# Last short attention: latent rows made ahead of the scores and normalised by ScalarE

## What was changed

The projection to the latent rows (`latent`) is issued ahead of the scores of the group in front, where it came after them, so their mean and variance (VectorE) come ahead of the maxima. Its weights are centred once, on VectorE at the stage's start, so that each latent row has mean zero; the normalisation is then one scaling, done by ScalarE (L499's VectorE operation is gone). The normalisation and the transpose of the latent rows come ahead of `shift0`, the subtraction of the maxima, where the transpose came after `shift1`. ScalarE now has the normalisation, the copy of the attention rows and the copy of the latent rows ahead of its first exponential.

```diff
+        w_lat0 = sb("w_lat0", [P, 64]) if latent else None
+        lat_sum = sb("lat_sum", [P, 2]) if latent else None
...
             yield "bias", front, f
+            yield "latent", back, b + 1
             yield "scores", front, f
-            yield "latent", back, b + 1
             yield "stats", front, f + 1
+            yield "norm_latent", back, b + 1
             yield "turn_att", back, b
-            yield "norm_latent", back, b + 1
+            yield "turn_latent", back, b + 1
             yield "shift0", front, f
             yield "out", back, b
             yield "shift1", front, f
-            yield "turn_latent", back, b + 1
...
 (ScalarE)
+                def normalise_latent(i, g):
+                    if latent:
+                        act.wait_ge(lat_rstd, i * GROUPS + g + 1)
+                        if i == 0 and g == 0:
+                            act.wait_ge(lat_zeroed, SLOTS)
+                        for s in slots_of(g):
+                            nc.scalar.activation(lat[s][:, 0:64], ps[s][:, 1, 3 * P:3 * P + 64], ACT.Identity,
+                                                 scale=lat_r[g][:, s % GS:s % GS + 1]).then_inc(lat_ready, 1)
...
 (VectorE)
                 def normalise(i, g):
+                    center_weights(i, g)
                     dve.wait_ge(rstd_ready, i * GROUPS + g + 1)
...
-                def normalise_latent(i, g):
-                    if latent:
-                        dve.wait_ge(lat_rstd, i * GROUPS + g + 1)
...
-                            nc.vector.tensor_scalar(lat[s][:, 0:64], ps[s][:, 1, 3 * P:3 * P + 64], lat_mv[g][:, at, 0:1],
-                                                    lat_r[g][:, at:at + 1], ALU.subtract, ALU.mult).then_inc(lat_ready, 1)
+                def center_weights(i, g):
+                    if latent and i == 0 and g == 0:
+                        dve.wait_ge(weights_loaded, 16 * len(loads))
+                        nc.vector.tensor_reduce(lat_sum[:, 0:1], w_lat[:], AX.X, ALU.add).then_inc(lat_summed, 1)
+                        dve.wait_ge(lat_summed, 1)
+                        nc.vector.tensor_scalar(lat_sum[:, 1:2], lat_sum[:, 0:1], 1.0 / 64, 0.0, ALU.mult, ALU.add).then_inc(lat_summed, 1)
+                        dve.wait_ge(lat_summed, 2)
+                        nc.vector.tensor_tensor(w_lat0[:], w_lat[:], lat_sum[:, 1:2].broadcast_to([P, 64]),
+                                                ALU.subtract).then_inc(w_lat_ready, 1)
...
 (TensorE)
                 def project_latent(i, g):
                     if latent:
+                        if i == 0 and g == 0:
+                            pe.wait_ge(w_lat_ready, 1)
...
-                            nc.tensor.matmul(ps[s][:, 1, 3 * P:3 * P + 64], hT[s][:, :, 0].rearrange("p b k -> p (b k)"), w_lat[:], start=True, stop=True).then_inc(lat_in_psum, 1)
+                            nc.tensor.matmul(ps[s][:, 1, 3 * P:3 * P + 64], hT[s][:, :, 0].rearrange("p b k -> p (b k)"), w_lat0[:], start=True, stop=True).then_inc(lat_in_psum, 1)
```

More of the change, by code:

```diff
@@ L163, in attention_phase @@
         kept = sem("kept")
+        lat_summed = sem("lat_summed")
+        w_lat_ready = sem("w_lat_ready")
         lat_in_psum = sem("lat_in_psum")
@@ L437, in copy_att @@
                         nc.scalar.activation(attT[s][:], ps[s][:, 0, 2 * P:3 * P], ACT.Copy).then_inc(attT_ready, 1)
-                in_order({"turn": copy_turned, "split": copy_qk, "turn_latent": copy_latent, "shift0": lambda i, g: exponential(i, g * GS),
+                in_order({"turn": copy_turned, "split": copy_qk, "norm_latent": normalise_latent, "turn_latent": copy_latent, "shift0": lambda i, g: exponential(i, g * GS),
                           "shift1": lambda i, g: exponential(i, g * GS + 1),
@@ L554, in finish @@
                             nc.vector.tensor_tensor(y_a[s][:], ps[s][:, 0, 0:P], x_kept[s][:], ALU.add).then_inc(out_ready, 1)
-                in_order({"stats": stats, "normalise": normalise, "latent": latent_stats, "norm_latent": normalise_latent,
+                in_order({"stats": stats, "normalise": normalise, "latent": latent_stats,
                           "split": split_qkv, "scores": maxima, "weigh": divide, "out": finish})
```

## The program it belongs to

```python
def mla_attention(x, Wq, Wdkv, Wuk, Wuv, Wo, ln_g, ln_b):
    b, t, _ = x.shape
    q = (x @ Wq.T).reshape(b, t, N_HEADS, HEAD_DIM).transpose(0, 2, 1, 3)
    latent = layernorm(x @ Wdkv.T, ln_g, ln_b)
    k = (latent @ Wuk.T).reshape(b, t, N_HEADS, HEAD_DIM).transpose(0, 2, 1, 3)
    v = (latent @ Wuv.T).reshape(b, t, N_HEADS, HEAD_DIM).transpose(0, 2, 1, 3)
    q = apply_rope(q)
    k = apply_rope(k)
    scores = jnp.einsum('bhqd,bhkd->bhqk', q, k) / np.sqrt(HEAD_DIM)
    causal = jnp.tril(jnp.ones((t, t), dtype=bool))
    scores = jnp.where(causal, scores, -jnp.inf)
    attn = jax.nn.softmax(scores, axis=-1)
    out = jnp.einsum('bhqk,bhkd->bhqd', attn, v).transpose(0, 2, 1, 3).reshape(b, t, D_MODEL)
    return out @ Wo.T
...
x = x + mla_attention(rmsnorm(x, norm1_w), ...)
```

## The kernel as it stood

| what | value |
|---|---|
| time, median of 3 runs | 1789.0 us (1786.06 to 1789.18) |
| profiled execution | 1785.96 us, span 1784.2 us |
| TensorE granted clock, mean | 0.942 |
| PE matmul busy, whole span | 1579.6 us (89%) |
| DVE / ACT / POOL busy, whole span | 1158.5 (65%) / 963.2 (54%) / 605.5 (34%) us |
| first transpose of `ffn1a`, after its weights have landed | 1510.06 us |
| idle of POOL before the latent variance (L345), in the stage | 41.4 us in 7 waits |
| idle of PEld before the latent transpose (L586), from VectorE's L499 | 12.7 us in 8 waits |
| idle of ACT before the copy of the latent rows (L420) | 10.6 us in 8 waits |

### Profiler output for the unedited kernel

One profiled execution on the slowest core, in us unless ns is written; L12 is line 12 of the kernel. 1 busy time (PEld: TensorE's weight loads), 2 busy tenths in 40 slices (PEclk: granted clock), 3 DMA queues, 4 the chain that ended last, 5 costly groups with the idle time before them and its releaser, 6 DMA issues. The chain is left out here.

```text
span 1784.2 us, 47628 instructions
## 1 busy us (share of the span) xinstructions
PE 1579.6 (89%) x16887; PEld 1256.2 (70%) x16902; DVE 1158.5 (65%) x2787; ACT 963.2 (54%) x1860; POOL 605.5 (34%) x613
## 2 busy tenths in 40 slices
PE   7956568699679999999999999999996996887998
PEld 5632356376448888888888888888885674665667
DVE  5644857365367778777777877877773774775444
ACT  4433045334247777777777777777774332443342
POOL 3321056212264433433443443443440442431000
PEclk9977789899889999999999999999998997998899
DMA  2110011200315445445445445544542001001100
GB/s 47 28 53 6 21 37 38 80 22 26 111 49 126 125 124 130 124 125 128 124 125 136 118 124 130 124 124 123 129 103 55 17 18 41 22 26 34 67 23 18
DMA packets 101945, 137.45 MB, mean 77 GB/s; under 512 B 27480, under 2 KB 71769, under 8 KB 101342
## 3 DMA queue, kind: packets, MB, share of 16 engines
q1 hardware_dynamic: 97094, 133.42, 29.2%
q10 hardware_dynamic: 4760, 2.80, 0.5%
HBM read 46.97 MB, written 10.49 MB: 32 GB/s over the span
## 5 line engine op out<-in xcount | busy, mean ns | idle before, releaser
L1864 DVE TENSOR_REDUCE xattn_part_max<-xattn_ring 128x1 f32<-128x400 f32 (+1 forms) x1024 | 518.4, 568 | 178.6 <-PE xattn_ring L1985 170.5
L1775 ACT ACTIVATE xattn_expo<-xattn_ps_b 128x512 f32<-128x512 f32 (+1 forms) x832 | 442.9, 603 | 105.1 <-PE xattn_ps_b L2008 102.5
L2008 PE MATMUL xattn_ps_b<-xattn_q_block,xattn_k_block 104*128 104x256 f32 (+1 forms) x1664 | 343.1, 300 | 2.2 <-DVE xattn_q_block L1876 1.5
L1985 PE MATMUL xattn_ring<-xattn_k_hi,xattn_q_bd_r 128*128 128x400 f32 (+1 forms) x1024 | 321.7, 375 | 9.2 <-DVE xattn_part_max L1864 8.2
L2008 PEld LDWEIGHTS xattn_ps_b<-xattn_q_block,xattn_k_block 104*128 104x128 f32 (+1 forms) x1664 | 279.5, 185 | 42.2 <-issue 18.3
L1682 POOL TENSOR_TENSOR xattn_k_lo<-xattn_k_full,xattn_k_hi 128x400 fp32r<-128x400 f32 (+1 forms) x128 | 133.9, 1046 | 474.3 <-ACT xattn_k_full L1747 469.5
L2023 PE MATMUL xattn_ps_o<-xattn_expo,xattn_v 128*32 128x128 f32 x6656 | 208.3, 274 | 0.0
L1985 PEld LDWEIGHTS xattn_ring<-xattn_k_hi,xattn_q_bd_r 128*128 128x128 f32 x1024 | 171.6, 190 | 31.2 <-issue 15.9
L2023 PEld LDWEIGHTS xattn_ps_o<-xattn_expo,xattn_v 128*32 128x32 f32 x6656 | 173.9, 110 | 26.4 <-issue 21.8
L1973 PE MATMUL xattn_ring<-xattn_w_kv,xattn_c 128*128 128x128 f32 (+1 forms) x832 | 115.2, 277 | 0.0
L1973 PEld LDWEIGHTS xattn_ring<-xattn_w_kv,xattn_c 128*128 128x128 f32 (+1 forms) x832 | 106.2, 190 | 11.4 <-issue 1.5
(11 more groups left out here) (415 smaller groups left out, 2593.9 us busy)
## 6 DMA issues: line engine op xcount, KB each, us to landing
xattn_k_block<-xattn_k_hi SPq DMA_DIRECT2D x256, 100.1 KB, 2.2
xattn_c<-ctxT SPq DMA_DIRECT2D x32, 800.5 KB, 4.1
xattn_k_block<-xattn_k_hi SPq DMA_DIRECT2D x256, 100.0 KB, 2.2
xattn_k_block<-xattn_k_lo SPq DMA_DIRECT2D x128, 100.1 KB, 2.2
xattn_k_block<-xattn_k_lo SPq DMA_DIRECT2D x128, 100.0 KB, 2.2
ffn0m_w<-moe_w SPq DMA_DIRECT2D x2, 1024.0 KB, 6.1
ffn1m_w<-moe_w SPq DMA_DIRECT2D x2, 1024.0 KB, 6.1
xattn_x<-x SPq DMA_DIRECT2D x16, 64.0 KB, 2.0
```

The lines of the kernel that those rows point to most:

```text
L1775: nc.scalar.activation(expo[n % EXPOS][0:kn, half * 512:half * 512 + 512], ps_b[0:kn, h % SCORES], ACT.Exp).then_inc(exp_ready, 1)
L1864: nc.vector.tensor_reduce(part_max[:, j, c:c + 1], src[:, 0:CK[c][1]], AX.X, ALU.max).then_inc(first_max, 1)
L1985: nc.tensor.matmul(dst[:, 0:w], q_bd_r[par][:, j * Q:(j + 1) * Q], k_hi[:, a:a + w], start=True, stop=True).then_inc(first_in_psum, 1)
L2008: m = nc.tensor.matmul(ps_b[0:kn, h % SCORES, blk % 2 * BC:(blk % 2 + 1) * BC], k_block[par][:, blk, k0:k0 + kn], q_block[par][:, blk * BC ...
```

## A guess before measuring

It took the seventh stage's 14.82 us half rounds, each ended by the latent chain, as the bound. Six halves at some 0.8 us, about 5 us, less the start gave about 4 us of 1789: 1785.0 us, range 1780 to 1789.

## On the chip

The edit saved 0.96% of the run time.

| | before | after |
|---|---|---|
| median time, 7 runs each | 1789.0 us (1783.38 to 1792.02) | 1769.52 us (1766.97 to 1778.06) |
| ratio | | 0.9904 (95% interval 0.989 to 0.9919), about 17 us less |
| profiled execution, span | 1784.2 us | 1776.3 us |
| the seventh stage, from its weights landing to the first transposes of the next stage | 142.76 us | 128.56 us |
| that first transpose to the end of the span | 131.38 us | 131.35 us |

The stage itself gave 14.20 us; what follows it kept its length. What precedes it is the same program in both kernels and still differs between executions: in the six traces of this study the stage's weights land between 1507.5 and 1516.4 us. The span of one profiled execution is therefore a poor measure here, and the stage is measured by itself.

A forecast was written before the change was run, and what follows sets the result against it.

The forecast's parts named there:

- a later start: Start of the seventh stage: VectorE centres weights before normalising both tiles, about 1.5 us less what later waits take up.
- the clock: TensorE's granted clock in the half rounds: no term in the sum, lower in more halves only in the slower case.
- the price of the chain: End of each half round: latent chain taken ahead, some 0.8 us saved a half, about 5 us over six halves.
- the sum for VectorE: VectorE up to its first output row in a half: 0.50 + 0.60 - 0.66 = 0.44 us sooner.
- its way to a slower time: Half rounds: lower clock more often, later shifts and exponentials; each half loses half a microsecond, 1793 us; chance of slower 0.06.
- The exponentials come later on ScalarE: ScalarE in each half: exponentials later, but the transposes needing them follow a whole projection later; no cost in the sum.

## Review

### Why the prediction was wrong

**The direction was right and the size was not.** Forecast was 1785.0 us (1780 to 1789), 4 us less than before: six half rounds (a half round is one turn of the loop, with one group of two tiles in front and the other at the back) at 0.8 us each, less about 1 us for a later start. Measured were 1769.5 us against 1789.0, a ratio of 0.9904. In the trace the stage went from 142.76 to 128.56 us, 14.20 us less. The main cause is that the latent chain (statistics, power, normalisation, transpose and copy of the latent rows) no longer stands between the maxima and the next projection: the half rounds got shorter at the same clock, from 14.82 to 13.41 us, and TensorE kept its full clock in all of them. The trace of the kernel before with unused products in TensorE's waits (stage 136.71 us, all halves at the full clock) divides the sum. 142.76 - 136.71 = 6.05 us were the clock, 4.42 in the six halves and 1.63 right behind them. The six halves then went from 88.87 to 79.75 us, 9.12 us by the shorter chain at the full clock (1.4 us in each of the first five, 2.0 in the last). The start cost 1.08 us. That makes 14.09 of the 14.20 us. Of the 10 us that the forecast lacked, about 4 lie in the price of the chain and 6 in the clock.

**First step that failed: the price of the chain in a half, 0.8 us forecast, 1.4 us measured** (14.82 to 13.41). The mechanism was as described, but the sum for VectorE, up to the output row that the next projection waits for, was incomplete. It took away VectorE's wait of 0.50 us for GpSimd's power and its normalisation of 0.60 us, and added 0.66 us (the latent products, now ahead of the scores) for the later maxima. It forgot that the latent statistics, 0.35 + 0.30 us, also stood between the maxima and the first output row; it only said where they would go. From the end of the maxima to the start of the output rows the kernel before took 2.08 us (1570.03 to 1572.11) and the kernel after 0.55 (1573.20 to 1573.75): 1.53 us less, where the forecast had 1.10 (the records overlap, so the gain is less than the sum of their lengths). Nor did the maxima come 0.66 us later. They began 9.42 us after the half's projection before, and 9.80 after, 0.38 later; the likely reason is that the latent products partly filled a pause of 0.42 us that TensorE's weight loads had in front of the scores. So the first output row came 1.53 - 0.37 = 1.16 us sooner (the maxima's end moved by 0.37), not 0.44. The projection followed it 0.10 us after its end instead of 0.35: 0.25 more, 1.41 in all.

**Second step that failed: the clock, put at nothing in the sum and feared with the wrong sign.** The prediction took one half of 14.82 us as the loop's period, and gave as its way to a slower time that a fuller TensorE would get the lower clock more often. The kernel before had that period only in every second half; the others took 16.30 us, with a granted clock of 0.90 on average and 0.50 (the 1.2 GHz level) from 1574.0 to 1575.5 us, after TensorE had been busy 0.50 us of the 1.5 from 1571.0 to 1572.5. The same pause was not followed by a fall in every half. With the change, and with useless products put into those pauses of the kernel before, the clock was 1.00 (2.4 GHz) in all six halves. So in the kernel before it was TensorE's pauses that brought the lower clock. The length of a pause does not decide it alone: in the changed kernel with only the transpose of the latent rows put back behind the second subtraction, TensorE waited 1.44 us in every half and its clock stayed at 1.00. The Trainium skill describes such a swing for another kernel, one with bf16 products that cycles through its PSUM banks, in "TensorE: Matmul & The Clock Gate", section "A second HAM failure mode: psum-queue depth-cycling": frequent short idles of TensorE between groups of products make its clock swing between its two levels. The traces agree on the swing: the longest of the waits at the end of a half was 1.22 us, the clock swung in every second half, and it cost 6.05 us of the stage. Whether PSUM has a part in it here, no run shows.

**What held.** The start cost 1.08 us, from the weights landing to the first projection (5.25 us before, 6.33 after), where about 1.5 was forecast: the three small operations took 0.6 us, and the first normalisation then stands behind the weights. The exponentials come later on ScalarE, and as forecast this hurt nothing: they ended at 1575.13 us, and the transposes that need them began at 1577.22, behind the next projection.

**No part of the diff does it alone.** With only the new order, VectorE still normalising, the kernel took 1785.6 us against 1786.4 of before: TensorE waited 2.09 us for the latent rows ahead of the first subtraction. With only ScalarE's normalisation in the old order it took 1799.6 us: ScalarE waited 1.95 us for the latent power ahead of its exponentials. With all but the last step, the transpose still behind the second subtraction, it took 1779.9 us: the copy of the latent rows came behind both exponentials, the half took 14.58 us, and what was left of the gain was nearly all clock. VectorE's shorter line was there in that kernel too (first output row 13.32 us after the projection, 13.31 in the changed kernel), so both of the projection's waits, for that row and for the copy, had to go. The order lets ScalarE normalise without waiting in front of its exponentials, and ScalarE's normalisation lets TensorE turn the rows without waiting in front of the subtractions.

**Still open.** The ratio stands for about 17 us (14.5 to 19.7), and against 23 further runs of the kernel before (median 1786.4 us) the changed kernel's median is 16.9 us lower; the stage in the two traces differs by 14.2. Whether the other executions of the kernel before had more halves at the lower clock, or the rest lies in other stages, these traces can't tell. Why a pause was followed by the lower clock in one half and not in the next stays open, and so does what centring the weights does by itself.

### What to carry to other kernels

Where several engines hand a loop to each other, write down everything that stands between two fixed points (here the end of the maxima and the next projection), with the reorder's removals taken from that list; a stage that "fits into a wait" elsewhere must also be taken away where it stood. Before taking one turn of a loop as its period, look at all its turns and at the granted clock of each: a pause of TensorE can cost clock after it as well as its own length, and unused products in the pause are a quick way to measure that share. A move that needs an engine to be free and a move that frees it can each be worth nothing or less alone.

### What the runs showed of the hardware that was not expected

The lower clock came in every second of the six half rounds of the kernel before, 1.48 us each time, and again right behind the sixth, with the same waits (about 1.22 and 0.49 us) at the end of all six. Total idle time alone hardly explains it: the changed kernel with only the transpose put back left PE idle 1.80 us in a half (14.58 - 12.78), close to the 2.00 us of the faster halves of before (14.82 - 12.82), and its clock was 1.00 in all six. Nor does the longest single wait explain it: it was 1.44 us in that kernel and 1.22 in the kernel before. ScalarE scaled two latent tiles out of PSUM in 0.52 us, VectorE needed 0.60 us for two with a subtraction besides.
